# Token shift by small transfers instead of matmuls, Wqv contracted on TensorE, and new instruction orders

**Profile.** How to read it: one execution, slowest core, us unless ns; L and a number is a source line. 1 busy time by engine, 2 the same in 40 slices (tenths; PEclk the granted TensorE clock), 3 DMA queues, 4 the chain that set the end, 5 groups by cost and what they waited for, 6 DMA issues and landing times.

```text
span 186.9 us, 6603 instructions; the slowest of 8 cores (185.3 to 186.9 us)
## 1 busy us (share of the span) xinstructions
PE 174.7 (93%) x2528; PEld 131.4 (70%) x2528; DVE 149.8 (80%) x348; ACT 132.0 (71%) x304; POOL 108.7 (58%) x196
## 2 busy tenths in 40 slices
PE   8899989999999999999688998999999999999990
PEld 2353456587878897888465847787887767789990
DVE  0869999898997665886296989959969999865884
ACT  3253763678678969887466497999886989799630
POOL 3426610633443737799986898514856797632473
PEclk9999999999999999999969999999999999999999
DMA  4489753409121710000101100201020002210001
GB/s 113 111 303 247 140 120 72 126 5 299 34 62 69 250 56 25 7 0 23 43 0 40 23 0 21 52 0 34 0 62 2 0 4 59 60 33 0 4 2 56
DMA packets 9195, 11.94 MB, mean 64 GB/s; under 512 B 1566, under 2 KB 6216, under 8 KB 9164
## 3 DMA queue, kind: packets, MB, share of 16 engines
q1 hardware_dynamic: 8876, 11.44, 22.9%
q10 hardware_dynamic: 288, 0.08, 0.2%
HBM read 7.82 MB, written 1.84 MB: 52 GB/s over the span
## 4 chain that ended last, share of the span: by engine, by line
PE 49%; POOL 17%; DVE 14%; DMA 7%; issue 6%; SPq 2%; ACT 2%; POOLq 0%; DVEq 0%
PE pair L646 40%; PE pair L649 9%; DVE work L1002 4%; POOL rn L1252 4%; DMA parts_scratch<-shared 3%; POOL rstd L1252 2%; DVE gm L1117 2%; DMA k_stack<-parts_scratch 2%; DMA x_in<-in_x 2%; POOL rn L1379 2%; SPq L1436 2%; POOL work L1252 2%; DVE ss L1161 2%; POOL logit L1252 1%; POOL raw L1252 1%
## 5 line engine op out<-in xcount | busy, mean ns | idle before, releaser
L1117 DVE TENSOR_REDUCE gm<-pair 128x2 f32<-128x1024 f32 x32 | 37.6, 1216 | 2.8 <-PE pair L646 2.8
L858 ACT ACTIVATE probs<-pair 128x1024 f32<-128x1024 f32 x32 | 32.5, 1024 | 7.9 <-PE pair L646 7.6
L646 PE MATMUL pair<-vt,probs 128*64 128x65 f32 x1024 | 35.1, 224 | 0.0
L646 PEld LDWEIGHTS pair<-vt,probs 128*64 128x64 f32 x1024 | 31.9, 138 | 4.5 <-issue 1.9
L1252 POOL TENSOR_TENSOR rn<-rn,neg_half 128x8 f32<-128x8 f32 x16 | 26.8, 1676 | 1.3
L646 PE MATMUL pair<-wqkv,h_t 128*128 128x512 f32 x48 | 25.4, 621 | 0.0
L858 ACT ACTIVATE wexp<-pair,wm 128x128 f32<-128x128 f32 x64 | 18.1, 378 | 5.3 <-DVE wm L1182 5.2
L1002 DVE TENSOR_TENSOR work<-pair,rot 128x512 f32<-128x512 f32 x32 | 21.1, 679 | 0.1
L1252 POOL TENSOR_TENSOR work<-work,rn 128x512 f32<-128x512 f32 x16 | 16.6, 1042 | 3.9 <-DVE work L1002 2.6
L646 PE MATMUL pair<-rest_k,w 128*114 128x128 f32 (+1 forms) x96 | 14.2, 275 | 0.0
L646 PEld LDWEIGHTS pair<-rest_k,w 128*114 128x114 f32 (+1 forms) x96 | 12.1, 178 | 2.1 <-issue 1.6
(11 more groups left out here) (165 smaller groups left out, 406.7 us busy)
## 6 DMA issues: line engine op xcount, KB each, us to landing
v_mix<-v_nat SPq DMA_DIRECT2D x14, 130.0 KB, 2.3
wqkv<-in_wqkv SPq DMA_DIRECT2D x2, 768.0 KB
rot<-in_tables SPq DMA_DIRECT2D x2, 512.0 KB, 3.6
spread<-in_spread SPq DMA_DIRECT2D x2, 384.0 KB, 6.8
parts_scratch<-shared SPq DMA_DIRECT2D x2, 384.0 KB, 4.9
w<-in_w SPq DMA_DIRECT2D x2, 341.0 KB
parts_scratch<-shared SPq DMA_DIRECT2D x2, 256.0 KB, 5.0
wo<-in_wo SPq DMA_DIRECT2D x2, 256.0 KB
```

The source lines that it names most:

```text
L646: return pe.matmul(b_out, lhsT, rhs, start=start, stop=stop, skip_group_check=True)
L858: return act.activation(dst, src, fn, **kw)
L1117: m = dve.tensor_reduce(gm[:, i % STEP_BUFFERS, s % 2, :], bank("max", s, k), AX, ALU.max, negate=True)
```

**Old kernel.**

- median of 3 runs: 189.13 us (188.95 to 189.44)
- profiled execution: 188.75 us, span of its slowest core 186.9 us
- busy, share of span: PE 93%, PEld 70%, DVE 80%, ACT 71%, POOL 58%
- chain that ended last: PE 49%, POOL 17%, DVE 14%, DMA 7%, issue 6%
- v_mix transfers on SP, issue to landing: 2.3 us median; 0.46 us for an issue
- kept copies on ScalarE: 8, median 260 ns
- Wqv products on GpSimd: 2, 2.49 us together
- residual sum of the last tile to its statistics (starts): 174.42 and 175.48 us
- stack transfer on the chain: ends at 28.04 us; then maxima on DVE

**Computes.**

```python
# first block: 16 logits per token come from Wqv (512 x 128) folded with Ws (1 x 40)
qv   = _lin(xn, Wqv, bqv).reshape(b, n, H, 1, QK) / np.sqrt(QK)       # H 16, QK 32
qv   = jnp.broadcast_to(qv, (b, n, H, R, QK))
comp = jnp.concatenate([qv, out], axis=-1) @ Ws.T + bs
comp = softmax(comp, axis=3)

# local layers, twice
def shift_token(t):                      # second half of the width comes from the token before
    t1, t2 = jnp.split(t, 2, axis=-1)
    t2 = jnp.pad(t2, ((0, 0), (1, 0), (0, 0)))[:, :-1]
    return jnp.concatenate([t1, t2], axis=-1)
...
x = x + o @ wo
h = shift_token(x)                       # this shift is the one that changes
h = (h - mu) / jnp.sqrt(var + 1e-05) * lg + lb
a, g = jnp.split(h @ w1 + b1, 2, axis=-1)
x = x + (a * gelu(g)) @ w2 + b2
```

**Modification.** The shift becomes one transfer on SP's queue, from the residual sum to the rows one partition down in a new tile `behind`, and a second one of one row to the next tile. VectorE reads `behind` (SBUF) where it read a PSUM bank. `keep` and the shifted identity `ahead` are gone. Wqv is loaded untransposed in 4 chunks and contracted by four matmuls with a 128x4 block of Ws (`qv_fold`), a fifth gives the bias; ScalarE takes both out (`qv_take`). The products on GpSimd, the sums on VectorE and a broadcast load of 256 KB go. All five lists of steps are new.

```diff
-                    elif kind == "shift":                       # TensorE
-                        l, j = ix
-                        pe.wait_ge(*upto("y", l, j))
-                        if j:
-                            pe.wait_ge(*upto("keep", l, j - 1))
-                        m = mm(z[:, 0:64], ahead[:, 0:P], yb[:, j, 64:D], True, j == 0)
-                        if j:
-                            m = mm(z[:, 0:64], ahead[:, P:], kept[:, j - 1, :], False, True)
...
+                    elif kind == "shift":                       # SP
+                        l, j = ix
+                        sp.wait_ge(*upto("y", l, j))
+                        if l:
+                            sp.wait_ge(*latest([("lnl_norm", 0, k) for k in (j, min(j + 1, T - 1))]))
+                        else:
+                            sp.wait_ge(*upto("clear"))
+                        sp.dma_start(behind[1:P, j, :], yb[0:P - 1, j, 64:D]).then_inc(s, 16)
+                        if j + 1 < T:
+                            sp.dma_start(behind[0:1, j + 1, :], yb[P - 1:P, j, 64:D]).then_inc(s, 16)
...
                         dve.wait_ge(*upto("shift", l, j))        # lnl_stats; lnl_norm alike
-                        for half, src in enumerate((yb[:, j, 0:64], bank("shift", l, j)[:, 0:64])):
+                        if j:
+                            dve.wait_ge(*upto("shift", l, j - 1))
+                        for half, src in enumerate((yb[:, j, 0:64], behind[:, j, :])):
...
+                    elif kind == "qv_fold":                     # TensorE
+                        pe.wait_ge(*upto("qv_weigh"))
+                        pe.wait_ge(s_fills, 2)
+                        pe.wait_ge(*upto("load_sums"))
+                        for c in range(4):
+                            mm(z[:, 4 * c:4 * c + 4], wqv_tmp[:, c, :], wblock[:, :])
+                        m = mm(z[:, H:2 * H], ones[:, :], bblock[:, :, :].rearrange("p c i -> p (c i)"))
...
+                    elif kind == "qv_take":                     # ScalarE
+                        act.wait_ge(*upto("qv_fold"))
+                        act.wait_ge(*upto("load_mirror"))
+                        A(wv[:, RAWC:RAWC + H], bank("qv_fold")[:, 0:H], ACT.Copy).then_inc(sem(name), 1)
+                        m = A(bias_v[:, RAWC:RAWC + H], bank("qv_fold")[:, H:2 * H], ACT.Identity, bias=bs[:, 0:1])
...
-                    elif kind == "qv_sum":                      # VectorE
-                        k, = ix
-                        dve.wait_ge(*upto("qv_prod"))
-                        m = dve.tensor_reduce((bias_v if k else wv)[:, RAWC:RAWC + H],
-                                              (bqv_tmp if k else wqv_tmp).rearrange("p (g w) -> p g w", w=QK), AX, ALU.add)
```

More of the change, by code:

```diff
@@ L74 @@
[L74 to L78, removed]
@@ new lines @@
+        max.0.1+1@01 st.0.0@23 v_proj@6 gturn.1.0@4 max.3.1@23 max.1.1@01 st.2.0@45 pv.0.0@6 max.4.0@23 st.3.0@45 max.5.0@01
+        pv.2.0@6 st.1.0@45 max.6.0@23 pv.3.0@6 max.7.0@45 max.2.1@01 gturn.0.1@2 gturn.2.0@3 pv.1.0@6 max.7.1@45 st.5.0@23
+        gturn.3.0@6 max.0.2@01 st.4.0+2@23 max.6.1@45 pv.5.0@6 max.4.1@01 st.6.0@23 max.5.1@45 pv.4.0@7 st.7.0@01 max.1.2@23
+        pv.6.0@6 out_turn@7 gturn.3.1@0 gturn.2.1@1 gturn.1.1@6 st.1.1@23 max.5.2@45 pv.7.0@0 max.2.2@67 st.0.1@23 max.4.2@45
@@ new lines @@
+        pv.1.1@1 gturn.0.2@2 out_back@3 st.4.1@67 max.3.2@01 max.6.2@45 pv.0.1@3 st.3.1@67 max.7.2@01 pv.4.1@2 st.2.1@45
+        max.0.3@67 pv.3.1@3 st.6.1@01 max.1.3@45 pv.2.1@2 st.5.1@67 st.7.1@01 max.5.3@45 pv.6.1@3 pv.5.1@2 st.1.2@01 max.7.3@45
+        st.0.2@67 pv.7.1@2 max.4.3@01 gturn.1.2@3 att_turn.0@4 gturn.3.2@5 gturn.2.2@6 gturn.0.3@7 wf.0@4 st.2.2@23 max.2.3@01
+        pv.1.2@5 pv.0.2@4 st.3.2@23 max.6.3@67 st.4.2@01 pv.2.2@5 n2_turn.0@4 st.5.2@23 max.3.3@67 pv.3.2@0 pv.4.2@4 m1.0.1@5
@@ new lines @@
+        m1.0.0@6 st.7.2@01 st.6.2@23 gturn.1.3@4 att_turn.1@7 m2.0@6 pv.5.2@5 pv.6.2@6 st.1.3@01 gturn.3.3@7 wf.1@4 h_turn.0.0@5
+        pv.7.2@2 st.2.3@01 st.0.3@45 gturn.2.3@6 qk.0.0.0@3 n2_turn.1@2 pv.1.3@0 pv.0.3@1 m1.1.1@2 m1.1.0@6 qk.0.0.1@0 m2.1@2
+        st.4.3@67 st.3.3@45 pv.2.3@1 st.5.3@67 pv.4.3@3 pv.3.3@2 att_turn.2@1 st.7.3@67 st.6.3@45 h_turn.0.1@1 wf.2@3 pv.5.3@2
+        pv.7.3@0 pv.6.3@3 qk.0.1.0@2 qkT.0.0.0@3 qkT.0.0.1@1 v.0.0@0 qk.0.1.1@4 n2_turn.2@5 s.0.0@67 m1.2.0@5 m1.2.1@3 m2.2@5
@@ new lines @@
+        v.0.1@2 pT.0.0.0@3 pT.0.0.1@5 o.0.0.0@3 att_turn.3@4 h_turn.0.2@5 o.0.0.1@6 wf.3@7 qk.0.2.0@4 qk.0.2.1@5 qkT.0.1.0@3
+        qkT.0.1.1@6 oT.0.0@7 n2_turn.3@3 s.0.1@01 wo.0.0@4 m1.3.0@2 m1.3.1@3 v.0.2@6 pT.0.1.0@7 m2.3@4 qkT.0.2.0@5 pT.0.1.1@0
+        o.0.1.0@4 o.0.1.1@7 qkT.0.2.1@1 h_turn.0.3@0 n_turn.0.0@5 qk.0.3.1@0 mg.0.0.2@1 mg.0.0.0@5 mg.0.0.1@4 s.0.2@67 oT.0.1@2
+        qk.0.3.0@3 ma.0.0.2@4 ma.0.0.0@2 ma.0.0.1@5 wo.0.1@1 mlp2.0.0@0 v.0.3@2 h_turn.1.0@0 pT.0.2.0@4 qkT.0.3.1@5 pT.0.2.1@3
@@ new lines @@
+        qk.1.0.0@0 qkT.0.3.0@1 o.0.2.0@4 o.0.2.1@5 s.0.3@23 oT.0.2@1 qk.1.0.1@4 wo.0.2@1 n_turn.0.1@5 pT.0.3.1@6 v.1.0@7
+        pT.0.3.0@1 mg.0.1.0@5 o.0.3.1@6 o.0.3.0@0 mg.0.1.2@1 qkT.1.0.0@6 mg.0.1.1@2 oT.0.3@5 ma.0.1.2@3 ma.0.1.1@2 ma.0.1.0@0
+        n_turn.0.2@1 wo.0.3@5 mlp2.0.1@0 mg.0.2.1@1 mg.0.2.0@4 h_turn.1.1@5 ma.0.2.1@0 ma.0.2.0@1 mg.0.2.2@4 qk.1.1.1@5
+        ma.0.2.2@4 qkT.1.0.1@0 qk.1.1.0@6 mlp2.0.2@4 n_turn.0.3@7 s.1.0@01 h_turn.1.2@7 mg.0.3.2@4 mg.0.3.1@5 mg.0.3.0@2 v.1.1@3
@@ new lines @@
+        ma.0.3.2@7 qk.1.2.0@2 ma.0.3.1@4 ma.0.3.0@5 qk.1.2.1@7 mlp2.0.3@6 qkT.1.1.1@4 pT.1.0.0@5 h_turn.1.3@6 qkT.1.1.0@0
+        pT.1.0.1@1 qk.1.3.1@2 qk.1.3.0@6 s.1.1@45 o.1.0.1@3 o.1.0.0@7 qkT.1.2.0@0 v.1.2@1 qkT.1.2.1@7 oT.1.0@3 pT.1.1.1@4
+        pT.1.1.0@5 wo.1.0@0 s.1.2@23 o.1.1.1@1 o.1.1.0@0 v.1.3@5 qkT.1.3.0@4 pT.1.2.0@0 qkT.1.3.1@1 pT.1.2.1@2 oT.1.1@4 s.1.3@67
+        n_turn.1.0@1 o.1.2.1@0 o.1.2.0@4 wo.1.1@5 oT.1.2@0 pT.1.3.0@4 pT.1.3.1@5 wo.1.2@0 o.1.3.0@1 o.1.3.1@4 mg.1.0.0@5
+        oT.1.3@4 mg.1.0.2@0 mg.1.0.1@1 wo.1.3@4 n_turn.1.1@6 mg.1.1.2@1 mg.1.1.0@4 ma.1.0.2@0 ma.1.0.0@5 mg.1.1.1@7 n_turn.1.2@6
@@ L124 @@
-        gelu.1.3.0 gelu.1.3.1
+        warm load_cols load_ident x_feat.1 x_feat.0 hi.1 hi.0 mid.1 mid.0 lay_k.1 lay_k.0 lay_k.3 lay_q_end.3 qv_take
+        lay_q_end.2 lay_k.2 gcopy.0.0 probs.0.0 gcopy.1.0 probs.2.0 raw.0.0 probs.3.0 raw.2.0 probs.1.0 raw.3.0 gcopy.2.0
+        gcopy.0.1 raw.1.0 probs.5.0 gcopy.3.0 probs.4.0 raw.5.0 probs.6.0 raw.4.0 probs.7.0 raw.6.0 gcopy.3.1 gcopy.1.1
+        probs.1.1 gcopy.2.1 probs.0.1 raw.7.0 raw.1.1 out_copy probs.4.1 gcopy.0.2 probs.3.1 raw.0.1 probs.2.1 lexp.0 raw.4.1
@@ new lines @@
+        raw.3.1 probs.6.1 raw.2.1 probs.5.1 probs.7.1 raw.5.1 probs.1.2 raw.6.1 probs.0.2 raw.7.1 att_feat.0 gcopy.1.2 gcopy.3.2
+        gcopy.0.3 gcopy.2.2 probs.2.2 lexp.1 raw.1.2 raw.0.2 probs.3.2 probs.4.2 n2_feat.0 raw.3.2 raw.2.2 probs.5.2 raw.4.2
+        relu.0.0 relu.0.1 probs.6.2 gcopy.1.3 probs.7.2 raw.5.2 att_feat.1 probs.1.3 raw.6.2 h_feat.0.0 raw.7.2 probs.2.3
+        probs.0.3 sq.0.0.0 lexp.2 n2_feat.1 gcopy.2.3 raw.1.3 gcopy.3.3 relu.1.1 relu.1.0 raw.0.3 sq.0.0.1 probs.4.3 probs.3.3
@@ new lines @@
+        probs.5.3 raw.2.3 att_feat.2 raw.4.3 raw.3.3 probs.7.3 probs.6.3 h_feat.0.1 raw.5.3 raw.7.3 raw.6.3 sq.0.1.0
+        qk_feat.0.0.1 qk_feat.0.0.0 lexp.3 v_nat.0.0 sq.0.1.1 n2_feat.2 relu.2.0 relu.2.1 wexp.0.0.0 wexp.0.0.1 p_feat.0.0.0
+        p_feat.0.0.1 att_feat.3 h_feat.0.2 sq.0.2.0 qk_feat.0.1.0 qk_feat.0.1.1 sq.0.2.1 o_f.0.0 v_nat.0.1 n2_feat.3 wexp.0.1.0
+        relu.3.0 relu.3.1 wexp.0.1.1 p_feat.0.1.0 p_feat.0.1.1 v_nat.0.2 qk_feat.0.2.0 h_feat.0.3 qk_feat.0.2.1 n_feat.0.0
+        sq.0.3.1 gelu.0.0.2 gelu.0.0.1 gelu.0.0.0 o_f.0.1 sq.0.3.0 wexp.0.2.0 wexp.0.2.1 h_feat.1.0 v_nat.0.3 p_feat.0.2.0
@@ new lines @@
+        p_feat.0.2.1 qk_feat.0.3.1 qk_feat.0.3.0 sq.1.0.0 o_f.0.2 wexp.0.3.1 wexp.0.3.0 n_feat.0.1 p_feat.0.3.1 sq.1.0.1
+        p_feat.0.3.0 gelu.0.1.0 gelu.0.1.2 gelu.0.1.1 o_f.0.3 qk_feat.1.0.0 v_nat.1.0 n_feat.0.2 gelu.0.2.1 gelu.0.2.0
+        h_feat.1.1 gelu.0.2.2 sq.1.1.1 qk_feat.1.0.1 n_feat.0.3 sq.1.1.0 h_feat.1.2 gelu.0.3.2 gelu.0.3.1 gelu.0.3.0 wexp.1.0.0
+        sq.1.2.0 wexp.1.0.1 sq.1.2.1 h_feat.1.3 p_feat.1.0.0 qk_feat.1.1.0 qk_feat.1.1.1 sq.1.3.1 p_feat.1.0.1 v_nat.1.1
+        sq.1.3.0 wexp.1.1.0 wexp.1.1.1 qk_feat.1.2.0 o_f.1.0 qk_feat.1.2.1 p_feat.1.1.0 p_feat.1.1.1 v_nat.1.2 wexp.1.2.0
@@ L132 @@
-        lsum.1 rowmax.7.3 attsum.1.0 attsum.1.1 res1.1 tables.0.3 ln2_stats.1 res3.0 edge ln3_stats.0 tables.0.2 ln2_norm.1
-        tables.1.2 ln3_norm.0 rden.2 lmax.2 tables.0.1 lsum.2 res3.1 sin.0.0.1 ln3_stats.1 ssq.0.0.1 ssq.0.0.0 cos.0.0.1
-        sin.0.0.0 attsum.2.0 ln3_norm.1 cos.0.0.0 attsum.2.1 turn.0.0.1 turn.0.0.0 tables.1.0 tables.1.3 res1.2 ln2_stats.2
-        ssq.0.1.0 sin.0.1.0 cos.0.1.0 turn.0.1.0 ln2_norm.2 rden.3 lmax.3 lsum.3 wmax.0.0.1 ssq.0.1.1 wmax.0.0.0 res3.2
```

(98 more changed lines are left out.)

108 lines of the change are left out of this document (23 added, 85 removed).

**After the run.** Slower: a run takes 3.0% more time than it did.

The changed kernel takes 195.09 us in the median (193.92 to 195.91, 4 runs) against 189.04 us for the kernel before (4 runs); the ratio is 1.0298 with a 95% interval of 1.0262 to 1.0333. It is slower by 6.0 us, outside the range forecast and on the other side. The ratios leave out runs in the chip's slower state (one die longer at a lower granted clock, or the run over 1.5% above the fastest of its kernel), the medians take all runs.

A forecast was written before the change was run, and what follows sets the result against it. TensorE was taken to bound the local layers and VectorE's maxima the early part. The terms -2.5 (shift matmuls), -1.0 (VectorE sums) and +0.7 (transfers) summed to -2.8 us, giving 186.3 us, range 183.2 to 189.4.

The forecast's parts named there:

- the new orders were put at nothing: Local layers: new orders got no term, only 2 to 3 us of other VectorE work behind most transfers.
- 2.5 us from TensorE's matmuls: Local layers: removing the eight shifts' 28 instructions from TensorE gains about 2.5 us, nearly all inside the two bound stretches.
- 0.7 us for the transfers: Between residual sum and statistics: VectorE stands 1 to 2 us at three tiles; having slack, charged 0.7 us in all.
- The net term: Token shift in the local layers: 2.5 us gained from TensorE's matmuls, less 0.7 us charged for transfers.
- The transfer's latency: Between residual sum and statistics: about 0.5 us issue and 2.3 us landing, where a matmul needed under 1 us.
- 1.0 us from the sums on VectorE: Early part: removing two reductions of Wqv products, 0.69 and 0.68 us, before the maxima gains 1.0 of 1.37 us.
- Five small matmuls are added early, where TensorE still waits: Early part: the five small matmuls added to TensorE fall where it still waits; no time was charged.
- The other side that was named: Statistics behind transfers come late four times by 1 us, TensorE waiting each time: 190.0 us; chance of slower 0.16.

**Why the prediction was wrong.**

The prediction was 186.3 us (183.2 to 189.4), faster with a chance of 0.74; the kernel took 195.09 us, against 189.04 us before. Two steps failed: the new orders were put at nothing except as cover for latency, and the shift's matmuls were taken to give back 2.5 us.

**Main cause: TensorE stood for its own instructions.** The prediction took the new orders only as places in which latency is covered, and did not look at what else hangs on them. Two loads of layer 1, 512 KB of tables and 768 KB of Wqkv, are paced by two steps of TensorE's list; the new list brings these steps together, and the loads are issued 1.85 us apart where it was 5.15 us. The 16 KB block of TensorE's next instructions, which came at 58.46 us in the pause between them, started at 62.41 us on the slowest core, with the end of the last packet of the load. TensorE stood from 62.27 to 64.83 us (on the other cores 0.4 to 3.1 us), and the granted clock was 0.50 from 64.2 to 71.0 us; four of the eight cores lost the clock there, for 3.4 or 6.8 us. With the second load issued later and nothing else changed, the kernel took 191.53 us: 3.6 of the 6.0 us. With the two loads issued together in the kernel before and nothing else changed, that kernel took 192.67 us instead of 189.17 us: as large a loss without any of the change's work.

The Trainium skill, "Runtime: NRT & Kernel Launch", section "Instruction fetch mechanics", says that an engine's instructions come in 16 KiB blocks of 256 over a queue that its sequencer drives, and that crossing a block is mostly hidden. The trace agrees with the block (packets of 16,384 bytes), and with "hidden" in the kernel before, where the block of 58.46 us cost nothing; in the kernel after it was not hidden, at 2.56 us.

**The range failed because the slowest core counts.** The cores that hardly stood lie close together: lowest span 185.3 us before, 185.9 us with the second load issued later. The slowest lie at 186.9 us before, 194.0 us after and 190.3 us with that load later. With the load moved, the change is thus 0.6 us slower on such a core, not 2.8 us faster; the rest is standing and the lower clock that follows it on some cores.

**2.5 us from TensorE's matmuls less 0.7 us for the transfers.** The 28 instructions of the shift went, the time did not. With the shift put back on TensorE in the new orders, the part from the last attention matmul to the end took 102.7 to 102.8 us, against 102.1 to 102.4 us with transfers. The kernel's time was the same, 195.53 us against 195.09 us, and with the second load issued later 191.28 us against 191.53 us. The net term was 0.5 us and not 1.8 us. TensorE was no longer busy throughout: from 155 to 181 us it idled 1.92 us, and 2.05 us with the matmuls back, where it had idled 0.29 us.

**The new orders, put at nothing, cost in the local layers.** From the last attention matmul to the end the best core took 98.2 us before, 102.1 us after, and 102.7 us in the new orders with the matmuls. About 2.4 us of that are four projection matmuls that only changed sides. What is left, an estimate from these figures, is 1.5 us lost with the transfers and 2.1 us with the matmuls. Which of the many moves in the orders makes it was not tried.

**The transfer's latency.** It was taken as 0.5 us of issue and 2.3 us to landing, from transfers of v_mix. Measured are 0.68 us and 2.95 us, and from the start of a residual sum to its statistics 3.75 to 4.41 us in the eight tiles (0.87 to 1.75 us before). The packets show where it goes: the 127 rows of 256 bytes start one after another, 14 ns apart, which takes 1.78 us in each of the eight transfers, while the 64 rows of 2,080 bytes of a v_mix transfer all start within 0.8 us. Another shape of the transfer was not tried. The new orders carry most of this latency: with the transfers in the old orders, in which the statistics stand close behind the sum, the kernel took 213.74 us, VectorE stood 25.5 us in eight waits, and the clock fell after TensorE had waited. In the new orders VectorE stood 4.7 us in four. So the transfers need the new orders, and the new orders give no gain of their own.

**1.0 us from the sums on VectorE.** The last attention matmul began at 83.8 us at best, once the second load was moved, where it was 87.0 us; less the 2.4 us of the four projection matmuls that no longer stand before it, 0.8 us remain. That is near the term, but the new orders act there too, and in the old orders no gain could be seen. On the slowest cores it was lost in the stand at 62 us.

**"Five small matmuls are added early, where TensorE still waits."** They stand in front of the spreading matmuls and wait for the load of Wqv, which ends at 11.70 us on the slowest core. Two other cores stood 1.6 and 2.3 us there and then ran 3.4 us at 0.50; on the first of them the first maxima came at 19.93 us, where the same core had 16.27 us before.

**The other side that was named**, four late statistics for 190.0 us, has the right mechanism for a small part and missed the largest. Its four waits of 1 us make 4.0 us, its sum took 4.4 us; VectorE's four waits measured 4.7 us.

What is left with the second load moved is 2.4 us on the slowest core, 190.3 us, and 0.6 us on the best, 185.9 us. The slowest waited until 28.31 us for the transfers that bring `q_stack`, landed at 28.28 us (25.5 to 27.7 us on the others), and then lost the clock from 28.9 to 32.3 us. The last attention matmul began 58.3 to 59.0 us after that landing on the seven cores that kept the clock, and 59.9 us after it on this one. In the kernel before, TensorE came to its first wait for such a transfer at 26.7 us or later and stood at most 0.49 us; in the new orders it comes at 24.3 us or later and stands until they land. So in this run the time of a core follows that landing; what sets the landing was not tried and stays open.

**What to carry to other kernels.**

A list of steps also paces the loads that hang on its steps: when an order moves, read the times of issue of the large transfers again and keep pauses between them, since here the block of TensorE's next instructions came late when two large loads followed each other. A wait marked "issue" in the middle of a group of equal matmuls is the sign, and the packets on the instruction queue settle it; the same mark between two steps was here a wait for a transfer. Taking work from the engine that is busy 99% of a stretch gives its time back only if what it then waits for becomes faster as well: here 28 instructions, counted as 2.5 us, were worth 0.5 us net of the transfers that replaced them.
